# Shared network computed for four token blocks at a time with stationary weights, one group ahead of the experts

### What is the reference?

```python
logits = x @ gate_w.T
topk_w, topk_idx = jax.lax.top_k(softmax(logits), 6)
# each of 64 experts takes up to 128 of the tokens that chose it
g = silu(einsum('ech,ehf->ecf', buf, w_gate))    # e 64, c 128, h 512, f 352
u = einsum('ech,ehf->ecf', buf, w_up)
d = einsum('ecf,efh->ech', g * u, w_down)
y = sum of d over a token's experts, times topk_w
# shared network, for every token, 704 hidden columns
y = y + (silu(x @ sh_gate.T) * (x @ sh_up.T)) @ sh_down.T
x = layernorm(x + y)
```

### What does the change do?

The shared network no longer goes one block of tokens per pass. It goes in eight groups of four blocks: its gate and up weights are the stationary operand, and the 512 tokens of a group the moving one, so the hidden values come out with the hidden columns on the partitions, as the down product needs them; the transposes SHT fall away and step SH splits the hidden values from SBUF. SP holds the last 64 gate and the last 64 up columns in one matmul job. A group's gate and up products are made one group ahead of its down products SD. The MoE is written out in full instead of looped; one order for all engines is made by a function: fifteen gate and up jobs and one down job come ahead of the first expert step, the rest is spread over the experts, a shared unit and the three weight splits at fixed places of each expert's row. Expert weights have three buffers instead of two. Shared weights are split in pieces of one chunk. Shared results are added to DRAM two blocks at a time. The last-but-one pass of attention, which has only its second and third stage, gets step lists of its own.

```diff
...
+        for name, cols in sizes.items():
+            self.wf[name] = [am[:, at:at + cols], am[:, at + cols:at + 2 * cols], z_cols[:, at2:at2 + cols]]
+            at += 2 * cols
+            at2 += cols
...
+PE_LAST = [
+    ("C", 0, 0), ("K", 0, 0), ("K", 1, 0), ("T", 0, 0), ("T", 1, 0), ("Q", 0, 0), ("Q", 1, 0), ("TX", 0, 0),
+    ("TX", 1, 0), ("M", 0, 0), ("M", 1, 0), ("R", 0, 0), ("M", 2, 0), ("M", 3, 0), ("C", 1, 0), ("MT", 0, 0),
+    ("MT", 1, 0), ("ST", 0, 0), ("ST", 1, 0), ("CT", 0, 0), ("ST", 2, 0), ("AV", 0, 0), ("ST", 3, 0),
+    ("AV", 1, 0), ("AV", 2, 0), ("AV", 3, 0), ("OUT", 0, 0), ("OUT", 1, 0),
+]
...
@@ -646,13 +690,15 @@
                 if b.is_(B):
 
                     sp.wait_ge(full, done_before(B, RING_A, RING_B, RING_C))
-                    loads.shared_half(sp, "SG")
-                    for s in range(2):
-                        loads.projection(sp, "WG", s, s)
-                        loads.projection(sp, "WU", s, s)
-                        if s == 0:
-                            loads.shared_half(sp, "SU")
-                        loads.down(sp, s, s)
+                    loads.shared_gate(sp)
+                    loads.shared_up(sp)
+                    for e in range(2):
+                        loads.projection(sp, "WG", e)
+                        loads.projection(sp, "WU", e)
+                        loads.down(sp, e)
+                if b.is_(B + 1):
+                    sp.wait_ge(full, done_before(B + 1, RING_A, RING_B, RING_C))
+                    loads.blocks(sp, x2T_d, 0)
...
-MOE = [
-    ("WG", 0), ("WU", 0), ("SG", 0), ("SU", 0), ("WG", 1), ("SG", 1), ("X", 0), ("SU", 1), ("WU", 1),
-    ("X", 1), ("G", 0), ("SHT", 0), ("SHT", 1), ("U", 0), ("WD", 0), ("G", 1), ("HT", 0), ("U", 1),
-    ("D", 0), ("HT", 1), ("WD", 1), ("SD", 0), ("D", 1),
-]
...
+def shared_jobs():
+    jobs = []
+    for g in range(GROUPS):
+        for j in range(SC6 - 1):
+            late = [("SH", g, j - 1)] if j else [("SH", g - 1, SC6 - 1)] if g else []
+            jobs.append([("SG", g, j)] + late + [("SU", g, j)])
+            if g and j < GROUP:
+                jobs.append([("SD", g - 1, j)])
+        jobs.append([("SP", g, SC6 - 1), ("SH", g, SC6 - 2)] + [("SH", g, SC6 - 1)] * (g == GROUPS - 1))
+    jobs[0:2] = [[("SG", 0, 0), ("SG", 0, 1)], [("SU", 0, 0)], [("SH", 0, 0), ("SU", 0, 1)]]
+    return jobs + [[("SD", GROUPS - 1, b)] for b in range(GROUP)]
+def all_jobs():
+    first = [("WS", "SG", c) for c in range(EC)] + [("WS", "SU", c) for c in range(EC)]
+    down = [("WS", "SD", c) for c in range(SC6)] + [("WG", 0), ("WU", 0), ("WD", 0)]
+    shared = shared_jobs()
+    order = list(first)
+    for n, job in enumerate(shared[:BEFORE_EXPERTS]):
+        order += job
+        if n >= 2:
+            order += down[:2]
+            down = down[2:]
+    assert not down
+    order += [("X", 0), ("X", 1)] + shared[BEFORE_EXPERTS]
+    left = shared[BEFORE_EXPERTS + 1:]
+    units, done = len(left), 0
+    for e in range(NX + 1):
+        if e < NX:
+            order.append(("G", e))
+        if e > 0:
+            order.append(("HT", e - 1))
+        if e < NX:
+            order.append(("U", e))
+        if 0 < e < NX - 1:
+            order.append(("X", e + 1))
+        if e + 1 < NX:
+            order.append(("WG", e + 1))
+        while done < units and done * (NX - 2) < (e + 1) * units:
+            order += left[done]
+            done += 1
+        if e + 1 < NX:
+            order.append(("WU", e + 1))
+        if e > 0:
+            order.append(("D", e - 1))
+        if 0 < e < NX:
+            order.append(("WD", e))
+    return order
...
+            loads.blocks(sp, x2T_d, 1)
+            sp.wait_ge(shared_low, MOE_SHARED["WS", "SU", EC - 1])
+            loads.projection(sp, "WG", 2)
+            loads.projection(sp, "WU", 2)
+            loads.down(sp, 2)
...
+                if step in MOE_WEIGHTS and step[1] + 3 < NX:
+                    name, e = step
+                    sp.wait_ge(w_low, MOE_WEIGHTS[step])
+                    if name == "WD":
+                        loads.down(sp, e + 3)
+                    else:
+                        loads.projection(sp, name, e + 3)
+                elif step[0] == "SP" and step[2] == SC6 - 1 and step[1] + 2 < GROUPS:
+                    sp.wait_ge(full, MOE_JOBS[step])
+                    loads.blocks(sp, x2T_d, step[1] + 2)
...
+            def add_shared(g, b):
+                n = MOE_ADDS["SD", g, b]
+                t = GROUP * g + b - 1
+                pool.wait_ge(free, MOE_FREED["SD", g, b])
+                if n > 1:
+                    pool.wait_ge(added, 16 * (n - 1))
+                own_wait(pool, taken)
+                pool.dma_start(moe_d[t * P:(t + 2) * P, :].rearrange("(t p) n -> p t n", p=P),
+                               sd32[:, b - 1:b + 1, :], accum_op=ALU.add).then_inc(added, 16)
...
-                    elif name in ("SG", "SU"):
-                        if s == 0 and name == "SG":
-                            pe.wait_ge(x2t_in, 16 * i + 16)
-                        if first:
-                            pe.wait_ge(shared_low, 1 if name == "SG" else 2)
-                        last = product(o[:, 0:HALF], lambda a, c: x2t[:, a, c, :],
-                                       lambda b, c: shared[name][:, b, c, s * HALF:(s + 1) * HALF], EC)
...
-                    elif name == "SHT":
-                        pe.wait_ge(prod, count(MOE_UPS, i, ("SU", 1)))
-                        for f in range(FC):
-                            f0 = S_START[FC * s + f]
-                            last = pe.transpose(o[:, f * P:(f + 1) * P], sh32[:, f0:f0 + P], ident[:, :])
-                    elif name == "D":
...
+            def shared_columns(step):
+                name, g, j = step
+                col = j * P if name != "SU" else FS + FC_ROWS + j * P
+                name_at = {("SG", 0, 0): "SG", ("SU", 0, 0): "SU"}.get(step)
+                return product(bank_of(step)[:, :].rearrange("p (b n) -> p b n", b=GROUP),
+                               lambda a, c: gu[:, a, c, col:col + P],
+                               lambda b, c: x2t[:, g % 2, :, b, c, :], EC,
+                               name_at and (lambda c: pe.wait_ge(shared_low, MOE_SHARED["WS", name_at, c])))
...
+                elif name == "SD":
+                    b0 = step[2] * P
+                    if step[2] == 0:
+                        pe.wait_ge(hidden, SC6 * (e + 1))
+                        pe.wait_ge(shared_low, len(MOE_SHARED))
+                    k = 0
+                    for f in range(SC6 - 1):
+                        for a, b in PASSES:
+                            pe.matmul(o[:, :], hs[:, s, a, f, b0:b0 + P], sd[:, b, f, :], start=(k == 0), stop=False)
+                            k += 1
+                    pe.matmul(o[:, :], hs[:, s, 0, SC6 - 1, b0:b0 + P], sd[:, 0, SC6 - 1, :], start=False, stop=False)
+                    last = pe.matmul(o[:, :], hs[:, s, 0, SC6 - 1, b0:b0 + P], sd[:, 1, SC6 - 1, :],
+                                     start=False, stop=True)
...
```

More of the change, by code:

```diff
@@ L76, in projection, with __init__ @@
[L76 to L85, removed]
+    def __init__(self, m, am, z_cols, weights, shared):
+        self.weights, self.shared = weights, shared
+        sizes = dict(WG=EC * F, WU=EC * F, WD=FC * E)
+        self.wf, at, at2 = {}, 0, 11264
+        for name, cols in sizes.items():
+            self.wf[name] = [am[:, at:at + cols], am[:, at + cols:at + 2 * cols], z_cols[:, at2:at2 + cols]]
+            at += 2 * cols
+            at2 += cols
+        half = EC * FS
+        self.stage = dict(SG=am[:, at:at + half], SU=z_cols[:, 16384 - half:16384], SD=z_cols[:, 7168:10240])
+        self.expert_out = am[:, at:at + 2 * E].rearrange("p (s n) -> p s n", s=2)
+        self.shared_out = am[:, at + 2 * E:at + 6 * E].rearrange("p (s n) -> p s n", s=4)
+        self.x2t = z_cols[:, 0:4096].bitcast(F16)\
+            .rearrange("p (s b a c n) -> p s b a c n", s=2, b=4, a=2, c=EC)
+        self.hidden = z_cols[:, 4096:10240].bitcast(F16)\
+            .rearrange("p (s a f n) -> p s a f n", s=2, a=2, f=SC6)
+        self.silu = z_cols[:, 10240:11264].rearrange("p (s n) -> p s n", s=2)
+        self.w_in = {(k, s): m.sem(f"{k}{s}_in") for k in sizes for s in range(3)}
+        self.shared_in = {k: m.sem(f"{k}_in") for k in ("SG", "SU", "SD")}
+        self.blocks_in = [m.sem(f"x2T_blocks_in{s}") for s in range(2)]
@@ new lines, in shared_gate, with shared_up @@
+    def shared_gate(self, sp):
+        sp.dma_start(self.stage["SG"].rearrange("p (c n) -> p c n", c=EC),
+                     self.shared["SG"].rearrange("(c p) n -> p c n", p=P)).then_inc(self.shared_in["SG"], 16)
+    def shared_up(self, sp):
+        edge = (SC6 - 1) * P
+        to = self.stage["SU"].rearrange("p (c n) -> p c n", c=EC)
+        src = self.shared["SU"].rearrange("(c p) n -> p c n", p=P)
```

(123 more changed lines are left out.)

360 lines of the change are left out of this document (169 added, 191 removed), and 9 rows, old and new, of tables (ACT_LAST, DVE_LAST).

### What does the profiler show before the change?

The page is one execution under the profiler, slowest core; times in us unless marked ns, Lnnn a source line. Parts: engine busy times, 40 slices in busy tenths (PEclk is TensorE's granted clock), DMA queues, the critical chain, the costliest instruction groups (busy, mean ns, idle before and its releaser), DMA issues. The chain is left out here.

```text
span 2230.2 us, 50352 instructions
## 1 busy us (share of the span) xinstructions
PE 2032.9 (91%) x17648; PEld 1300.6 (58%) x17648; DVE 1662.9 (75%) x3743; ACT 1022.2 (46%) x1585; POOL 684.7 (31%) x663
## 2 busy tenths in 40 slices
PE   8899999999999999999999743999999999999980
PEld 3556666666666666666566421666666666666650
DVE  6457888888888888978887764767767776776766
ACT  5325453545354434534453423554545555454534
POOL 1111313431343134214422334333333333333320
PEclk9999999999999999999999855999999999999995
DMA  6701011101100110011010313788878878887858
GB/s 228 66 22 51 2 49 50 43 7 49 50 30 20 49 50 21 29 49 49 0 49 31 112 47 97 211 247 253 241 225 258 245 225 241 257 241 226 258 134 306
DMA packets 135029, 268.71 MB, mean 120 GB/s; under 512 B 32400, under 2 KB 42640, under 8 KB 134992
## 3 DMA queue, kind: packets, MB, share of 16 engines
q1 hardware_dynamic: 105712, 217.74, 29.7%
q0 software_dynamic: 25088, 42.10, 10.0%
q10 hardware_dynamic: 4192, 8.39, 1.0%
HBM read 208.73 MB, written 59.51 MB: 120 GB/s over the span
## 5 line engine op out<-in xcount | busy, mean ns | idle before, releaser
L696 POOL TENSOR_SCALAR_AFFINE_SELECT scratch<-scratch 128x1024 f32<-128x1024 f32 x64 | 70.5, 1101 | 731.6 <-ACT scratch L921 731.0
L721 PE MATMUL ring<-xT_split,tion_then_expert_weights 128*128 128x256 f16 x2304 | 270.6, 275 | 9.3 <-POOL xT_split L674 5.6
L721 PE MATMUL ring<-tion_then_expert_weights,xT_split 128*128 128x512 f16 x1152 | 261.1, 382 | 0.0
L721 PEld LDWEIGHTS ring<-xT_split,tion_then_expert_weights 128*128 128x128 f16 x2304 | 222.1, 98 | 51.2 <-issue 12.0
L107 POOL DMA_INDIRECT slot_table<-table_records,slot_of_choice x192 | 223.0, 1161 | 85.0 <-issue 56.6
L905 ACT ACTIVATE scratch<-ring 128x512 f16<-128x512 f32 x224 | 130.6, 595 | 213.5 <-PE ring L721 210.5
L721 PEld LDWEIGHTS ring<-tion_then_expert_weights,xT_split 128*128 128x128 f16 x1152 | 109.4, 98 | 133.7 <-issue 10.1
L1021 DVE CUSTOM_DVE_ANT_0 quad<-quad,causal_penalty 128x128 f32<-128x128 f32 (+1 forms) x512 | 164.6, 394 | 15.5 <-PE quad L791 12.5
L982 DVE SCALAR_TENSOR_TENSOR scratch<-ring,scratch 128x512 f16<-128x512 f32 x192 | 129.2, 684 | 54.4 <-ACT scratch L905 54.4
L1266 POOL DMA_INDIRECT expert_sums<-tion_then_expert_weights,scatter_index x64 | 141.5, 2212 | 59.5 <-POOL scatter_index L1263 55.7
L721 PE MATMUL ring<-scratch,xT_split 128*128 128x256 f16 x1152 | 133.9, 273 | 3.0 <-DVE scratch L982 3.0
(11 more groups left out here) (201 smaller groups left out, 4015.6 us busy)
## 6 DMA issues: line engine op xcount, KB each, us to landing
tion_then_expert_weights<-in_w_gate SPq DMA_DIRECT2D x64, 704.0 KB, 6.6
tion_then_expert_weights<-in_w_up SPq DMA_DIRECT2D x64, 704.0 KB, 7.4
tion_then_expert_weights<-in_w_down SPq DMA_DIRECT2D x64, 512.0 KB, 4.7
tion_then_expert_weights<-in_w_down SPq DMA_DIRECT2D x64, 192.0 KB, 5.6
xT_in<-in_xT SPq DMA_DIRECT2D x16, 512.0 KB, 4.6
x_in<-in_x SPq DMA_DIRECT2D x16, 512.0 KB, 5.0
x_rows<-scratch SPq DMA_DIRECT2D x16, 512.0 KB, 2.8
expert_sums<-scratch SPq DMA_DIRECT2D x16, 512.0 KB, 3.7
```

What stands on the lines that cost most here:

```text
L696: pool.affine_select(out=p32[:, g % 2, :, 0:2 * P], in_=p32[:, g % 2, :, 0:2 * P], compare_op=ALU.is_ge, fill=0.0, base=0, pattern=[[0, 4] ...
L721: last = pe.matmul(out_, left(a, c), right(b, c), start=(n == 0), stop=(n == 3 * chunks - 1))
```

### How long did it take before?

| | us |
|---|---|
| time, median of 3 runs | 2240.79 (2230.01 to 2241.28) |
| the profiled execution, its own time | 2231.83 |
| span of its profile | 2230.2 |
| PE (TensorE) busy | 2032.9 |
| DVE (VectorE) busy | 1662.9 |
| ACT (ScalarE) busy | 1022.2 |
| POOL (GpSimd) busy | 684.7 |
| granted TensorE clock, mean | 0.961 |

### What happened to the run time?

The kernel now needs 2.4% less time.

The changed kernel takes 2182.24 us (median of 4, 2180.9 to 2182.84), the kernel before 2240.47 us (median of 4; 2229.99 to 2242.53 over all its executions in this study). The ratio is 0.9756, with a 95% interval of 0.9732 to 0.978. The profiled execution of the changed kernel has a span of 2179.1 us, that of before 2230.2 us: 51.1 us less. The executions of the kernel before spread over 12 us, so the difference of the medians (58 us) and that of the two profiles (51 us) are both good readings, and the ratio lies between them. Those executions lie near 2231 us or near 2240 us; why was not looked into.

A forecast was written before the change was run, and what follows sets the result against it. TensorE was taken to bound the experts' stage. The terms 25 + 23 + 5 - 5 - 4 = 44 us gave 2197 us from the median and 2188 from the profiled run; the forecast was 2192 us, between 2170 and 2218.

The forecast's parts named there:

- TensorE bounds the stage, and what leaves it leaves the time: Experts' stage: TensorE is busy all of a late window at full clock, so columns taken off it shorten the time.
- The stationary weights by themselves give nothing; the transposes and one down matmul give 25 us: Shared network: gate and up stay near 7.2 us a block; six transposes and one down matmul save 0.8 us per pass.
- Shared work ahead of the experts fills the wait for the first gathered tokens, and the stage begins 4 us sooner, together 23 us: Start of the experts' stage: 43 us of shared jobs fill the 18.5 us wait; split pieces allow an earlier start.
- The reordered pass of attention gives 5 us: Last-but-one attention pass: the last sequence's transposes and products no longer stand behind the third stage, 5 us gained.
- The low clock and the pieces of weights cost 5 us at the start: Start of the experts' stage: low clock and weights arriving in pieces may give back 5 us of the gain.
- VectorE holds weight splits back, 4 us: Expert rows: VectorE, with 8.7 us of work in 11.8 us rows and running in order, may delay splits; 4 us lost.
- The last adds stay as they were: End of the kernel: the last adds and the final norm were expected to stay, with no term in the sum.

### Why the prediction came true, and where its terms were off

The main cause of the gain is that the experts' stage, which TensorE bounds, got shorter by 38.5 us, from 805.9 to 767.4 us. TensorE's busy time in it fell by 29.2 us, and 20.4 us of idle time at its start were filled; 11.1 us of new waits took part of that back, 3.2 in the middle and 7.85 at the end. The trace shows each part, and a run of its own bears out the work (transposes put back) and the filled wait (shared work put back behind it).

- *TensorE bounds the stage, and what leaves it leaves the time: right.* From 1500 to 2000 us it is busy 99.7 to 100 us of each 100 in the changed kernel. With the 192 transposes put back on TensorE alone the kernel took 2197.66 us, 15.4 us more, although VectorE, DMA and weights had nothing added. A DMA share of 0.9 and VectorE's 76 us in 100 did not set the pace.
- *The stationary weights by themselves give nothing; the transposes and one down matmul give 25 us: the mechanism right, the size small, measured 29.* A block's gate and up products cost 7.12 us against 7.16 before (both have 16,896 columns). Without its idle times the stage went from 785.1 to 755.9 us. By starts a block's shared products cost 10.8 us where they cost 11.8: the transposes save 0.66 us, the down product 0.29 (3.67 for 3.96) and the gate and up products 0.04, 1.0 us a block instead of the forecast's 0.8. (32 times that is 2.5 us more than the 29.2; an estimate is that most of it is the end of the pipeline, which each of the new waits leaves in the busy time: 0.16 us, as a job of 1.95 us has the next one 1.79 us behind it.) The Trainium skill, page "TensorE: Matmul & The Clock Gate", section "Back-to-back issue gap", gives an isolated gap of N/2.4 + 2.5 ns; an estimate by it is 216 ns for 512 columns and 149 ns for 352, and the starts in this trace agree (5.18 us for 24, and 1.79 us for 12). The same section has 131 ns for 512 columns in a sustained stream of weight loads and matmuls; the 24 matmuls of a shared unit, each with its weight load, show 0.216 us, and the measurement decides.
- *Shared work ahead of the experts fills the wait for the first gathered tokens, and the stage begins 4 us sooner, together 23 us: right, a little small.* TensorE's waits there fell from 20.8 us (2.3 and 18.5) to 0.4. With four gate and up jobs ahead instead of fifteen and a down job, 17.0 us of idle came back and the kernel took 2200.36 us, 18 us more. The earlier start, by splitting the weights in pieces, is 4 us when attention has its old order: the first shared matmul comes 6.1 us behind the last slot matmul, where it was 10.0.
- *The reordered pass of attention gives 5 us: a little small, measured 6.6.* It takes 9.1 us off the chain to the last slot matmul, and 2.5 us return ahead of the first shared matmul. With the old order alone the first shared matmul came 6.6 us later and the kernel took 2187.29 us, 5.1 us more.
- *The low clock and the pieces of weights cost 5 us at the start: wrong, no cost against before.* The changed kernel does start at the low clock (granted 0.50, the level of 1.2 GHz, from 1347.2 to 1352.0 us, then 0.99 to 1384): its first 156 matmuls took 36.64 us where their spacing of 0.216 gives 33.7, with 0.2 for the end of the last, so 2.8 us were lost, and the pieces of weights cost no wait above 0.4 us. But the kernel before lost more in the same way: 3.0 us in its first two jobs (3.68 and 3.26 us for what later took 1.95), and 1.5 us behind the wait for the gathered tokens (1.13 us for four transposes and 2.98 us for a job that later take 0.63 and 1.95).
- *VectorE holds weight splits back, 4 us: right in kind, half the size.* In the middle TensorE lost 3.2 us to the splits of up weights. Another 4.8 us are at the end, where shared units have run out: 2.0 us because a row is too short for VectorE's work, and 2.74 us because its order puts the last hidden split behind the scaling of the expert before and the last down weights. Together 8.0 us.
- *The last adds stay as they were: failed, and priced at nothing.* Adds to DRAM go one after another, since each waits for the one before. The Trainium skill, page "DMA: Bandwidth & Descriptors", section "Rules for kernel authors", gives the reason for such a wait between accumulating transfers on the same bytes: each reads its destination and writes it later, so the other has to wait for its semaphore. No run here leaves that wait out. The changed kernel adds shared results in pairs of blocks, 512 KB each, and has two of these among the adds of its last experts (at 2071.2 and 2095.9 us); the first took 10.2 us of the chain. VectorE then waited 4.95 us for an add, and TensorE for VectorE, 5.83 us. With the last two pairs left out TensorE's wait was 2.74 us, the stretch behind the last matmul 10.4 us instead of 14.6, and the kernel took 2175.11 us, 7.1 us less. Against the kernel before only the 3.1 us of TensorE's wait are a loss, as its stretch behind the last matmul was 14.9 us. With transposes put back, and so with a slower TensorE, the wait was 2.74 us again: the gain on TensorE uncovered the chain.

The terms forecast make 44 us. Measured on the two profiles: 29.2 (work) + 20.4 (idle filled) + 10.4 (attention and the earlier start) - 11.1 (new waits) = 49 us, which with 2.2 us of drift in unchanged code is the 51.1 us of the two spans. The costs forecast, 9 us, come near the 11.1 measured only by luck: 5 of them were not there, VectorE's were twice as large, and the adds' 3.1 had been left out. The forecast of 2192 us is 11 us above the profiled execution of the changed kernel (2180.9) and 10 above the median: of the 11, 4 because it was set above the 2188 that the sum gives from the profiled execution before, 5 by the terms, 2 by the drift.

Three parts of the change have no run of their own: the shared weights split in pieces, whose 4 us are read from the traces alone, the third buffer of expert weights, and the adds in pairs. Before, TensorE had no idle time from 1400 to 2100 us, so a third buffer had none to take away there.

### What carries over to other kernels?

Where one engine is busy all the time, price a new arrangement of its work by columns and spacing first: here the change of the stationary operand was worth nothing by itself, and the gain came from the transposes that it made needless and from one down matmul of eighteen. Look for work without a dependence on a late result and put it ahead of the wait for that result, as much as the wait is long; here eleven gate and up jobs and a down job were worth 16 us in the span and 18 us between the medians. When the bounding engine gets faster, follow the serial chains that ran just beside it to their end. What the runs suggest, but none tried, is to make filler work last to the final row and to keep the largest transfers of the chain away from its end.

### What did the runs show that was not expected?

- A shared add of 512 KB has a median of 9.5 us from issue to landing, one of 256 KB before the change 5.6 us. The merged adds are fewer, 16 instead of 32, but each one holds the chain longer, 10.2 and 6.9 us in the last rows. Whether two single adds would take less in all was not run.
- Writing out the MoE as straight code did not slow TensorE: the traffic of the larger instruction queue (q8) went from 0.38 to 0.90 MB, and no wait in the rows of experts is put down to it.
- Code that is the same in six kernels ended between 1248.6 and 1252.8 us, a spread of 4 us in one execution each. A difference of 5 us in the time is read more safely by cutting the spans at the same places.
